# Layer 0 of a graph network: every 24 groups, SyncE fetches one of 96 gathered columns row by row

## What was changed

Layer 0 gets the side fetch that layer 1 has. Fifteen columns (the last of a group, for groups 27 to 147 and 195 to 387, 24 apart) are fetched by SyncE, 16 rows in three groups, so 128 rows in 24, into a buffer of their own; the fetch ends three groups ahead of its use. GpSimd leaves these columns out, and TensorE transposes the fourth column from the side buffer. In both layers the row numbers come into SyncE's registers five or six at a time in each group, not sixteen in every third. For space, the node rows loaded beside (`node_h`) have one buffer and not two, and are loaded two groups later.

```diff
 class SideRows:
     def fetch(self, queue, engine, g, until_used):
...
         first, part = after // self.every * SIDE_LOAD, after % self.every
-        if part == 0:
-            _, self.loaded = self.nc.values_load_multi_w_load_instructions(
-                self.numbers[0:1, i % 2, first:first + SIDE_LOAD], engines=(engine,), min_val=0,
-                max_val=self.s.nodes - 1,
...
-        for r in range(SIDE_LOAD * part // self.every, SIDE_LOAD * (part + 1) // self.every):
-            queue.dma_start(self.rows[first + r:first + r + 1, i % 2, :], self.table[bass.ds(self.loaded[r], 1), :]
+        r0, r1 = (first + SIDE_LOAD * k // self.every for k in (part, part + 1))
+        _, loaded = self.nc.values_load_multi_w_load_instructions(
+            self.numbers[0:1, i % 2, r0:r1], engines=(engine,), min_val=0, max_val=self.s.nodes - 1,
...
+        for r, number in zip(range(r0, r1), loaded):
+            queue.dma_start(self.rows[r:r + 1, i % 2, :], self.table[bass.ds(number, 1), :]
                             ).then_inc(self.landed[i % 2], 16)
...
 def edges_of_layer0(nc, s, mem):
...
-        node_h, node_hT = sb("node_h", [P, 2, 4, D]), sb("node_hT", [P, 4, P])
+        node_h, node_hT = sb("node_h", [P, 4, D]), sb("node_hT", [P, 4, P])
...
+        gap = (first.groups, first.groups)
+        by_sync = SideRows(nc, ctx, semaphore, s, mem, "sync0", 3, 3, mem.h_dram, place_of, s.groups, gap)
+        sides = (by_sync,)
...
-                for j in range(J):
+                for j in range(J - any(g in side.uses for side in sides)):
                     pool.indirect_dma_start(rows[:, ch, j, :], None, mem.h_dram,
...
-                pe.wait_ge(landed[ch], (g // CH + 1) * (16 * J))
+                pe.wait_ge(landed[ch], gathers_until(sides, g) * 16)
                 reach(pe, hT_ready[k], g // 2)
+                source = [rows[:, ch, j, :] for j in range(J)]
+                for side in sides:
+                    if g in side.uses:
+                        source[J - 1] = side.wait_landed(pe, g)
                 for j in range(J):
-                    t = pe.transpose(turned[k][:, j, :], rows[:, ch, j, :], mem.ident)
+                    t = pe.transpose(turned[k][:, j, :], source[j], mem.ident)
...
             load_nodes(0)
+            by_sync.take_numbers(sp, 0)
             for g in range(s.groups):
                 ch, (edges, c) = g % CH, column_of(g)
+                if g == first.groups - 1:
+                    sp.wait_ge(index_made, 1)
+                by_sync.fetch(sp, mybir.EngineType.SP, g, until_turned)
                 sp.wait_ge(scanned, (g + 1) * J)
                 sp.dma_start(run_rows(mem.best_dram[edges.n][0:edges.rows, :], edges.columns)[:, c * H:(c + J) * H],
                              best[:, ch].rearrange("p j h -> p (j h)")).then_inc(stored[ch], 16)
-                for u, first_tile, tiles in unit_at(g, 0):
+                for u, first_tile, tiles in unit_at(g, 2):
                     if u + 1 < len(units):
                         load_nodes(u + 1)
```

More of the change, by code:

```diff
@@ L913, in __init__ @@
                                             for x in ("landed", "numbers_landed"))
-        self.loaded = None
     def take_numbers(self, queue, i):
@@ L935, in fetch @@
         first, part = after // self.every * SIDE_LOAD, after % self.every
-        if part == 0:
-            _, self.loaded = self.nc.values_load_multi_w_load_instructions(
-                self.numbers[0:1, i % 2, first:first + SIDE_LOAD], engines=(engine,), min_val=0,
-                max_val=self.s.nodes - 1,
-                skip_runtime_bounds_check_because="a node's number, which the reference itself indexes with")
-        for r in range(SIDE_LOAD * part // self.every, SIDE_LOAD * (part + 1) // self.every):
-            queue.dma_start(self.rows[first + r:first + r + 1, i % 2, :], self.table[bass.ds(self.loaded[r], 1), :]
+        r0, r1 = (first + SIDE_LOAD * k // self.every for k in (part, part + 1))
+        _, loaded = self.nc.values_load_multi_w_load_instructions(
+            self.numbers[0:1, i % 2, r0:r1], engines=(engine,), min_val=0, max_val=self.s.nodes - 1,
+            skip_runtime_bounds_check_because="a node's number, which the reference itself indexes with")
+        for r, number in zip(range(r0, r1), loaded):
+            queue.dma_start(self.rows[r:r + 1, i % 2, :], self.table[bass.ds(number, 1), :]
                             ).then_inc(self.landed[i % 2], 16)
@@ L1001, in sb, with column_of @@
             return ctx.enter_context(nc.sbuf_tensor("e0_" + name, shape, dt))
+        def column_of(g):
+            return (first, g * J) if g < first.groups else (second, (g - first.groups) * J)
         landed, h_turned, z_ready, stored = sems("landed"), sems("h_turned"), sems("z_ready", J), sems("stored")
@@ L1014, in edges_of_layer0, with place_of @@
         best = sb("best", [P, CH, J, H])
+        def place_of(g):
+            edges, c = column_of(g)
+            return edges.n, c
+        gap = (first.groups, first.groups)
+        by_sync = SideRows(nc, ctx, semaphore, s, mem, "sync0", 3, 3, mem.h_dram, place_of, s.groups, gap)
+        sides = (by_sync,)
         turned = [ctx.enter_context(nc.psum_tensor(f"e0_turned{k}", [P, J, P], F32)) for k in range(2)]
@@ L1036, in edges_of_layer0 @@
         sorted_beside = group_of_portion(s, 2 + SORT_PORTIONS)
-        def column_of(g):
-            return (first, g * J) if g < first.groups else (second, (g - first.groups) * J)
         @block.gpsimd
@@ L1116, in _, with until_turned @@
             dve.tensor_copy(mem.final[1][:], best[:, (s.groups - 1) % CH, J - 1, :])
+        def until_turned(eng, g):
+            eng.wait_ge(h_turned[g % CH], g // CH + 1)
         @block.tensor
@@ L1147, in _ @@
                     for t in range(tiles):
-                        mm = pe.transpose(search.bank[:, t * P:(t + 1) * P], node_h[:, u % 2, t, :], mem.ident)
+                        mm = pe.transpose(search.bank[:, t * P:(t + 1) * P], node_h[:, t, :], mem.ident)
                     mm.then_inc(nodes_turned, 1)
@@ L1188, in load_nodes @@
                 first_tile, tiles = units[u]
-                reach(sp, nodes_turned, u - 1)
-                sp.dma_start(node_h[:, u % 2, 0:tiles],
+                reach(sp, nodes_turned, u)
+                sp.dma_start(node_h[:, 0:tiles],
                              mem.h_dram[first_tile * P:(first_tile + tiles) * P, :].rearrange("(t p) d -> p t d", p=P)
```

## The computation

```python
# layer 0: the largest of the neighbours' hidden rows, for each source node
neighbors = input_matrix[edge_trg]
neighbors_repr = jax.nn.relu(neighbors @ fc_w + fc_b)            # 128 -> 512
agg = jax.ops.segment_max(neighbors_repr, edge_src, num_segments=n_nodes)
agg = jnp.maximum(agg, 0.0)
return jnp.concatenate([input_matrix, agg], axis=1) @ weights_matrix
...
# layer 1: the mean of the messages, for each target node
msg = jax.nn.relu(jnp.concatenate([x[src], edge_attr], axis=-1) @ W_msg + b_msg)
summed = jax.ops.segment_sum(msg, dst, num_segments=n)
```

## Baseline

| what | value |
|---|---|
| time, median of three runs | 4647.07 us (4645.34 to 4647.18) |
| the profiled execution, its own time | 4647.55 us |
| its span | 4645.8 us |
| busy in the span: PE, DVE, POOL | 3431.7 us (74%), 2570.3 us (55%), 3302.2 us (71%) |
| from 600 to 1000 us (400 us of layer 0): PE, DVE, POOL busy, DMA share | 348.55, 324.27, 306.62 us, 0.74 |
| from 1800 to 2200 us (400 us of layer 0): PE, DVE, POOL busy, DMA share | 375.64, 271.92, 301.34 us, 0.73 |
| the granted clock of TensorE in those two | 0.98, 0.99 |

### One profiled run, no edit

The page is one execution under the profiler, slowest core; times in us unless marked ns, Lnnn a source line. Parts: engine busy times, 40 slices in busy tenths (PEclk is TensorE's granted clock), DMA queues, the critical chain, the costliest instruction groups (busy, mean ns, idle before and its releaser), DMA issues. The chain is left out here.

```text
span 4645.8 us, 56069 instructions
## 1 busy us (share of the span) xinstructions
PE 3431.7 (74%) x14280; PEld 2079.8 (45%) x14280; DVE 2570.3 (55%) x5705; ACT 1208.4 (26%) x3291; POOL 3302.2 (71%) x3449
## 2 busy tenths in 40 slices
PE   1288898888989999999677666666666666666654
PEld 0144444444444444444565444444444444444433
DVE  8788788878666666666464333333333333333337
ACT  7211111111222222222364222222222222222223
POOL 0177777777777777777675777777777777777765
PEclk9999999999999999999898888888888888888865
DMA  4177777777777777777685555555555555555534
GB/s 128 55 254 259 259 260 258 266 259 258 261 262 260 266 264 261 261 266 262 198 247 177 166 159 161 159 158 163 160 160 159 160 159 162 159 159 160 162 105 122
DMA packets 375325, 933.04 MB, mean 201 GB/s; under 512 B 86814, under 2 KB 155078, under 8 KB 324968
## 3 DMA queue, kind: packets, MB, share of 16 engines
q1 hardware_dynamic: 197432, 562.76, 33.7%
q0 software_dynamic: 118784, 263.15, 21.2%
q10 hardware_dynamic: 58800, 103.64, 6.1%
HBM read 389.92 MB, written 539.28 MB: 200 GB/s over the span
## 5 line engine op out<-in xcount | busy, mean ns | idle before, releaser
L1050 POOL DMA_INDIRECT e_rows<-h_dram,index x1564 | 1519.5, 972 | 667.0 <-issue 476.1
L1315 POOL DMA_INDIRECT e_rows<-message_dram,index x1548 | 1461.9, 944 | 501.2 <-issue 471.8
L1099 DVE SCALAR_TENSOR_TENSOR e_best<-e_best,mask,e_z 128x512 f32<-128x512 f32 x1564 | 1168.6, 747 | 514.8 <-PE e_z L1135 415.4
L1135 PE MATMUL e_z<-fc_w,e_hT 128*128 128x512 f32 x3128 | 1440.9, 602 | 0.0
L1422 DVE SCALAR_TENSOR_TENSOR e_total<-e_total,mask,e_message 128x128 f32<-128x128 f32 x1564 | 544.2, 348 | 1318.1 <-ACT e_message L1392 1252.6
L1362 PE MATMUL e_z<-e_rows,ident_wide 128*128 128x512 f32 x750 | 519.6, 781 | 603.1 <-DMA e_rows<-message_dram,index 602.6
L1135 PEld LDWEIGHTS e_z<-fc_w,e_hT 128*128 128x128 f32 x3128 | 571.0, 193 | 562.1 <-issue 480.8
L1171 ACT COPY e_hT<-e_turned 128x512 f32<-128x512 f32 x391 | 229.1, 586 | 1666.4 <-PE e_turned L1127 1631.4
L1365 PEld LDWEIGHTS e_z<-wm_attr,e_attrT 128*128 128x128 f32 x3128 | 520.5, 237 | 241.6 <-issue 241.6
L1392 ACT ACTIVATE e_message<-e_z 128x512 f32<-128x512 f32 x391 | 227.6, 582 | 1270.0 <-PE e_z L1365 1258.2
L1365 PE MATMUL e_z<-wm_attr,e_attrT 128*128 128x128 f32 x3128 | 516.4, 320 | 0.0
(11 more groups left out here) (185 smaller groups left out, 2265.2 us busy)
## 6 DMA issues: line engine op xcount, KB each, us to landing
best_dram<-e_best SPq DMA_DIRECT2D x391, 1024.0 KB
result_dram<-e_total ACTq DMA_DIRECT2D x391, 256.0 KB
e_attr<-in_edge_attr_dram SPq DMA_DIRECT2D x391, 224.0 KB
side_sync_rows<-message_dram SPq DMA_DIRECT2D x2048, 0.5 KB
e_rows<-h_dram,index POOLq DMA_INDIRECT x1564
e_rows<-message_dram,index POOLq DMA_INDIRECT x1548
e_attr<-in_edge_attr_dram SPq DMA_DIRECT2D x391, 30.0 KB
h_dram<-h SPq DMA_DIRECT2D x14, 448.0 KB
```

What stands on the lines that cost most here:

```text
L1050: pool.indirect_dma_start(rows[:, ch, j, :], None, mem.h_dram, bass.IndirectOffsetOnAxis(mem.index[edges.n][:, c + j:c + j + 1], 0)).then_ ...
L1099: dve.scalar_tensor_tensor(best[:, ch, j, :], state, mem.mask[edges.n][:, c + j:c + j + 1], z[j][:], ALU.add, ALU.max).then_inc(scanned, 1)
L1135: pe.matmul(z[j][:], hT[:, k, j, :], mem.fc_w[:], start=True, stop=True).then_inc(z_ready[j], 1)
L1315: pool.indirect_dma_start(rows[:, ch, j, :], None, mem.message_dram, bass.IndirectOffsetOnAxis(mem.index[BY_DST][:, c:c + 1], 0)).then_inc ...
```

## A guess before measuring

The prediction took GpSimd's gathers to set the pace: 4647 us less 19 for 15 gathers gave 4628, plus 1 us for TensorE lagging at the end, 4629 us, between 4624 and 4640 us 8 times in 10.

## Measured

| | before | after |
|---|---|---|
| time, median (lowest to highest) | 4647.12 us (4645.34 to 4650.0) | 4782.74 us (4779.84 to 4788.58) |
| span of the profiled execution | 4645.8 us | 4779.6 us |

The account below looks back on a forecast made before the run.

Parts of the forecast that it names:

- what bounds layer 0: Layer 0: GpSimd's gathers set the pace, 1.277 us a column and 5.1 us a group; TensorE has 0.57 us a group spare.
- what a gather is worth: Layer 0, GpSimd: each column costs 1.277 us on the path, so taking 15 gathers off saves 19.2 us.
- the sum of SyncE's time in a group: Layer 0, SyncE: row fetches at about 0.4 us each, 2 to 3 us a group with register loads, fit its 4.8 us wait.
- The lead of the side columns: Layer 0: rows queued with 1,024 KB stores have about two to three groups, 10 to 15 us, to land.
- the single buffer for the node rows: Layer 0: it is loaded some five groups ahead of its use and costs nothing.
- In layer 1 the register loads are only spread out: Layer 1: SyncE still waits 411.2 us for its buffers and GpSimd sets the pace; 0 to 1 us either way.
- The slow rival: Layer 0: row fetches behind 1,024 KB stores land late or delay stores, about 4698 us; slower by over 0.2% given 0.05.

## Review

### Why the prediction was wrong

The main cause, outright: the change made SyncE the slowest engine of layer 0, because it issues a register load in 360 of the 391 groups, behind a 1,024 KB store, and such a load holds SyncE for 3.2 us at the median, 951.6 us in sum. With the loads put back to one in three groups, in both layers, and all else of the change kept, the kernel took 4629.87 us where the change took 4782.74 us. With as many loads in layer 0, but each moved ahead of the store, it took 4635.27 us.

**Right: what bounds layer 0, and what a gather is worth.** The prediction priced 15 gathers at 1.277 us each, 19.2 us, and expected 4629 us. With the loads put back the kernel measured 18.0 us below its 4647.89 us of before, and with 1,920 rows of fixed numbers and no loads 14.6 us below. The gain was there to be had, and layer 1's time did not move (1932.7 us of gathers before, 1932.8 us after).

**Wrong: the sum of SyncE's time in a group.** The step that failed reads "so 2 to 3 us a group here with the register loads", and from it that this fits into SyncE's wait of 4.8 us. The rows are indeed about 2.4 us a group. But the loads were never priced: they stood in the sum without a number. They take 2.65 us on average, more than the rows, and with rows and store SyncE arrives at 5.55 us in a group with a load, where a group took 5.10 us before. That is 163 us over these groups; the 31 groups without a load took 4.25 us each and gave 26 us back, which leaves the 137 us that layer 0 lost. The lead of the side columns and the single buffer for the node rows were enough where SyncE came in time: with the loads put back TensorE waited for neither, while in the change it waited 112.4 and 39.3 us for them.

**Where the number could have been read.** The trace of before held 128 loads in layer 1, of sixteen registers, at 1.225 us each. Five or six registers in each group, in place of sixteen in every third, sound like no more work than before, and the registers are as many; but there is one load in each group where there had been one for three. Priced at 1.225 us a load, with about 2.1 us of rows at 0.4 us each and 0.32 us of store, SyncE would have come to about 3.7 us a group, and the prediction would still have said that it fits. The rest, the stretch from 1.2 to 3.2 us behind a large store, was in no row of before: no load there followed a store of 1,024 KB. It took the run that moved the same loads ahead of the store to show it: 1.312 us each at the median.

**Wrong: "In layer 1 the register loads are only spread out".** There SyncE waited 411.2 us for buffers before and 9.3 us after: 384 loads add up to 534.1 us in the records where 128 had taken 156.8 us. Layer 1's time stayed because SyncE stopped just short of being its slowest engine, not because the loads cost nothing. How near it is shows in the profiled execution with layer 0's loads moved ahead of the store, whose layer 1 has the same loads and rows: there TensorE waited 644.3 us for edge attributes, which SyncE fetches too, against 58.0 us in the change, and the gathers took 1941.6 us, 8.8 us more.

**The slow rival named the symptom, not the cause.** It had rows behind large stores land late and stores hold VectorE up, at about 4698 us. Both were seen: TensorE waited 112.4 us for 15 side columns, VectorE 355.7 us for stores. But with rows of fixed numbers, as many and in the same queue, without loads, the kernel took 4633.28 us, and with the loads put back, when neither wait was left, 4629.87 us. A late store and a late row were what a late SyncE looks like from the other engines.

### What to carry to other kernels

Before an engine gets more work because it "only waits", write down everything that it issues in one period, each with a duration of its own, and compare the sum with the period; a wait of 4.8 us of 5.1 us is used up by two kinds of instruction that were counted as one. Load registers in few loads: in layer 1 one load of sixteen took 1.225 us, and three loads for the same sixteen took 4.17 us together. Put them ahead of a large DMA issue, not behind it: here the same loads took 1.312 us ahead of a 1,024 KB store and 3.196 us behind it, though the row fetches that then stood behind the store took up a part of what was saved. When three engines begin to wait at once, follow the waits to the one that has stopped waiting: here SyncE's 1862.7 us had become 153.7 us.

### What the runs showed of the hardware

- What a load into SyncE's registers takes depends on where it begins and on how many registers it fills. In layer 1 of the change, loads of five that begin at a multiple of sixteen numbers took 0.78 us at the median and loads of five that begin five numbers later 1.33 us; a load of sixteen took 1.225 us in the kernel before. The Trainium skill, "Runtime: NRT & Kernel Launch", section "Instruction fetch mechanics", gives about 200 ns for each register even in bulk. By that, as an estimate, sixteen would take 3.2 us and five 1.0 us; the measurement decides, and by it sixteen took about half as long again as a well-placed five, and less than an ill-placed five.
- A load right behind the issue of a 1,024 KB store took 3.196 us at the median, ahead of it 1.312 us. The store's own issue shows as only 0.36 us in the profile, so its after-effect is seen in what stands behind it. Row fetches meet it too: in the run with rows of fixed numbers, with no load between, the third and fourth row behind a store took 1.066 and 0.748 us to issue at the median, where the median row of the change took 0.228 us. By what SyncE is held there is not shown. The Trainium skill, "Perfetto Trace Analysis", section "DMA Instruction — HWDGE (DVE, Sync)", describes a block for making descriptors that is locked until one DMA's are all made, and counts the wait for that lock into the next DMA's shown time. By that alone the first row behind the store would be the long one; it took 0.279 us and the second 0.274 us, so the measured rows do not bear it out, and of loads no run here shows by what they are held.
